# Spectral tower: transform over w in f32, single-copy spills of the transform over y, and PSUM banks dealt anew

### What is the reference?

```python
B, H, W = (16, 64, 64)
WIDTH, LAYERS, M1, M2 = (32, 4, 12, 12)

def spectral_conv(x, w1, w2):
    b, c, h, w = x.shape
    x_ft = jnp.fft.rfft2(x)
    out_ft = jnp.zeros((b, w1.shape[1], h, w // 2 + 1), dtype=x_ft.dtype)
    out_ft = out_ft.at[:, :, :M1, :M2].set(jnp.einsum('bixy,ioxy->boxy', x_ft[:, :, :M1, :M2], w1))
    out_ft = out_ft.at[:, :, -M1:, :M2].set(jnp.einsum('bixy,ioxy->boxy', x_ft[:, :, -M1:, :M2], w2))
    return jnp.fft.irfft2(out_ft, s=(h, w))
h = layer_norm(x @ fc0_w + fc0_b, ln0_g, ln0_b)
h = jnp.transpose(h, (0, 3, 1, 2))
for i in range(LAYERS):
    w1 = w1r[i] + 1j * w1i[i]
    w2 = w2r[i] + 1j * w2i[i]
    x1 = spectral_conv(h, w1, w2)
    x2 = jnp.einsum('bchw,oc->bohw', h, conv_w[i]) + conv_b[i][None, :, None, None]
    h = x1 + x2
    h = jnp.transpose(h, (0, 2, 3, 1))
    h = layer_norm(h, ln_g[i], ln_b[i])
    if i < LAYERS - 1:
        h = gelu(h)
    h = jnp.transpose(h, (0, 3, 1, 2))
h = jnp.transpose(h, (0, 2, 3, 1))
h = gelu(h @ fc1_w + fc1_b)
h = gelu(h @ fc2_w + fc2_b)
h = h @ fc3_w + fc3_b
```

### What does the change do?

The constant of the transform over w and its input `spec_y` become f32, and the transform takes one f32 product per frequency instead of three f16 passes. Each of the four fills of the transform over y is emptied by a single copy, fills 0 and 2 by ScalarE and 1 and 3 by VectorE, at chunks 2 and 3; ScalarE does it between gelu and the copy to f16. Both halves of the variance now gather in bank 6, so each half waits until the one before it is read. The bank so freed, 7, takes the fourth fill of the first inverse transform; the fills 2 and 3 are made together at chunk 6, and the fourth is emptied at the head of chunk 7. The two mixing spills stand next to each other.

```diff
--- before.py
+++ after.py
@@ -88,7 +88,7 @@
     half = np.repeat([1.0, -1.0], 64)
     c["sign"] = np.stack([half, -half, np.full(128, 1.0 / CH), np.ones(128)], 1)
     out = {k: v.astype(np.float32) for k, v in c.items()}
-    for name in ("fwd_y", "fwd_w", "inv_w", "inv_y"):
+    for name in ("fwd_y", "inv_w", "inv_y"):
         out[name] = split16(c[name])
     return {k: np.ascontiguousarray(v) for k, v in out.items()}
 
@@ -113,7 +113,7 @@
 
 
     fwd_y = sb("fwd_y", [128, 2 * 2 * SK], F16)
-    fwd_w = sb("fwd_w", [128, 2 * 2 * RK], F16)
+    fwd_w = sb("fwd_w", [128, 2 * RK], F32)
     inv_w = sb("inv_w", [96, 2 * 4 * SIDE], F16)
     inv_y = sb("inv_y", [SK * QI, 2 * QI * SIDE], F16)
     ident = sb("ident", [128, 128], F32)
@@ -151,7 +151,7 @@
     rows = sb("rows", [128, QCOLS], F32)
     SQ = 2
     squares = sb("squares", [128, SQ * CHUNK], F32)
-    spec_y = sb("spec_y", [128, 2 * CH * 2 * SK], F16)
+    spec_y = sb("spec_y", [128, CH * 2 * SK], F32)
     half_inv = [sb(f"half_inv{n}", [SK * QI, 2 * CH * SIDE], F16) for n in range(2)]
     mixed = sb("mixed", [96, VCOLS], F32)
     spec = sb("spec", [128, MODES * QI], F32)
...
@@ -207,13 +207,14 @@
 
     logit_ps, bias_ps = bank[5], bank[7]
 
-    var_ps = [bank[6][:, 0:VARS], bank[7][:, 0:VARS]]
+    var_ps = bank[6][:, 0:VARS]
+    half_ps = (bank[2], bank[3], bank[2], bank[7])
 
     names = ("first_in norm_in late_in early_step fc0_ready late_step fold_w centered vary_done vary_act vary_dve spec_stored "
              "mixed_loaded tok_stored x_loaded x_high x_split "
              "inv_half_ps inv_half_high inv_half conv_done dev_ready square_ready var_added "
              "var_read rstd_step rstd_ready rstd_stored cls_stored normed gelu_done "
-             "h_high h_ready rows_in fy_done fy_high fy_taken "
+             "h_high h_ready rows_in fy_done fy_act fy_dve "
              "fw_done fw_act fw_dve mix_done mix_act mix_low bias_ps "
              "fc1_done fc1_act fc2_done fc2_act fc3_done logit_taken tok_turned tok_ready")
     s = {n: sem(n) for n in names.split()}
@@ -242,9 +243,9 @@
 
         return half_inv[g % 2][:].rearrange("p (h x e j) -> p h e x j", h=2, x=WQ * 4, e=8)[:, part, 2 * f:2 * f + 2]
 
-    def spec_y_view(part, f):
-
-        return spec_y[:].rearrange("p (h e c k) -> p h c e k", h=2, k=KX, c=CH)[:, part, 8 * f:8 * f + 8]
+    def spec_y_view(f):
+
+        return spec_y[:].rearrange("p (e c k) -> p c e k", k=KX, c=CH)[:, 8 * f:8 * f + 8]
 
     def mix_out(f):
 
@@ -257,6 +258,12 @@
     def has_forward(g):
 
         return 0 <= g < FORWARD
+
+    def takes(g, t):
+        return (TAKE_INVERSE_AT if g <= FORWARD else LAST_TAKE_AT).get(t, ()) if has_inverse(g + 2) else ()
+
+    def first_takes(g, t):
+        return TAKE_INVERSE_FIRST_AT.get(t, ()) if g <= FORWARD and has_inverse(g + 2) else ()
 
     def inverses(g, t, late):
         return (INVERSE_AT if g <= FORWARD else LAST_INVERSE_AT).get((t, late), ()) if has_inverse(g + 2) else ()
@@ -280,9 +287,12 @@
     MIX_AT = {(0, 0): ((1, 0),), (0, 1): ((1, 1),), (1, 0): ((2, 0),), (1, 1): ((2, 1),)}
     FIRST_MIX_AT = NCH - 1
     FORWARD_Y_AT = {(1, 1): 0, (2, 0): 1, (2, 1): 2, (3, 0): 3}
+    TAKE_Y_AT = {2: (0, 1), 3: (2, 3)}
     FORWARD_W_AT = 4
     VARY_AT = {5: 0, 6: 1}
-    INVERSE_AT = {(5, 1): (0,), (6, 0): (1,), (6, 1): (2,), (7, 0): (3,)}
+    INVERSE_AT = {(5, 1): (0,), (6, 0): (1,), (6, 1): (2, 3)}
+    TAKE_INVERSE_AT, LAST_TAKE_AT = {5: (0,), 6: (1, 2)}, {6: (0, 1, 2, 3)}
+    TAKE_INVERSE_FIRST_AT = {7: (3,)}
     LAST_INVERSE_AT = {(6, 0): (0, 1), (6, 1): (2, 3)}
     MIX_BANKS = ((0, 2), (1,))
 
@@ -454,12 +464,12 @@
                     pe.wait_ge(s["mix_low"], len(MIX_BANKS) * FORWARD)
 
                     pe.wait_ge(s["fc2_act"], FC2_BEFORE)
-            if f >= 2:
-
-                pe.wait_ge(s["inv_half"], D_FILLS * gd + f - 1)
+            if f == 2:
+
+                pe.wait_ge(s["inv_half"], D_FILLS * gd + 1)
             mv = mixed[:].bitcast(F16).rearrange("p (o m e) -> p e o m", e=2, o=8)
             for j in range(2):
-                mm = product(inv_ps[f % 2][0:SK * QI, j * 256:(j + 1) * 256],
+                mm = product(half_ps[f][0:SK * QI, j * 256:(j + 1) * 256],
                              lambda e: mv[:, e, 2 * f + j, :],
                              lambda e: inv_w[:, e * 256:(e + 1) * 256])
             mm.then_inc(s["inv_half_ps"], 1)
@@ -471,13 +481,13 @@
                 pe.wait_ge(s["norm_in"], n_loads["norm_in"])
 
             half, n = divmod(t, HALF_NCH)
-            if n == 0 and g > 0:
-                pe.wait_ge(s["var_read"], 2 * g + half - 1)
+            if n == 0 and 2 * g + half > 0:
+                pe.wait_ge(s["var_read"], 2 * g + half)
             for x in range(2):
                 row = x * VAR_ROWS + n * WQ
                 for j in range(4):
                     c = (t % SQ) * CHUNK + j * 2 * VARS + x * VARS
-                    mm = nc.tensor.matmul(var_ps[half][CH * j:CH * (j + 1), :],
+                    mm = nc.tensor.matmul(var_ps[CH * j:CH * (j + 1), :],
                                           mean_sel[:, CH - WQ - row:2 * CH - WQ - row], squares[:, c:c + VARS],
                                           start=(n == 0 and x == 0), stop=(n == HALF_NCH - 1 and x == 1))
             mm.then_inc(s["var_added"], 1)
@@ -527,7 +537,7 @@
                     pe.wait_ge(s["late_in"], n_loads["late_in"])
                 pe.wait_ge(s["rows_in"], 16 * 2 * T_FILLS * (g + 1))
             if f >= 2:
-                pe.wait_ge(s["fy_taken"], A_FILLS * g + f - 1)
+                pe.wait_ge(s[("fy_act", "fy_dve")[f % 2]], 2 * g + 1)
             elif g > 0:
                 pe.wait_ge(s[("vary_act", "vary_dve")[f]], 2 * g)
             rv = rows16.rearrange("p (e w c) -> p e w c", e=2, w=128)
@@ -539,16 +549,16 @@
 
         def forward_w(g):
 
-            pe.wait_ge(s["fy_taken"], A_FILLS * (g + 1))
+            pe.wait_ge(s["fy_act"], 2 * (g + 1))
+            pe.wait_ge(s["fy_dve"], 2 * (g + 1))
             if g > 0:
 
                 pe.wait_ge(s["mix_low"], len(MIX_BANKS) * g)
-            yv = spec_y[:].rearrange("p (e m k) -> p e k m", e=2, k=KX)
+            yv = spec_y[:].rearrange("p (m k) -> p k m", k=KX)
             for f, ks in enumerate(B_SETS):
                 for j, k in enumerate(ks):
-                    mm = product(inv_ps[f][:, j * 2 * RK:(j + 1) * 2 * RK],
-                                 lambda e: yv[:, e, k, :],
-                                 lambda e: fwd_w[:, e * 2 * RK:(e + 1) * 2 * RK])
+                    mm = nc.tensor.matmul(inv_ps[f][:, j * 2 * RK:(j + 1) * 2 * RK], yv[:, k, :], fwd_w[:],
+                                          start=True, stop=True)
                 mm.then_inc(s["fw_done"], 1)
 
         def vary(g, h):
@@ -572,9 +582,6 @@
                 if has_inverse(g + 3):
 
                     pe.wait_ge(s["inv_half"], D_FILLS * (g + 3 - nq + 1) - 1)
-            if (n, half) == (1, 0) and has_inverse(g + 3):
-
-                pe.wait_ge(s["inv_half"], D_FILLS * (g + 3 - nq + 1))
             for k in (range(0, 7), range(7, KX))[half]:
                 for j in range(4):
                     m = (4 * f + j) * KX + k
@@ -707,7 +714,7 @@
 
                 act.wait_ge(s["conv_done"], 8 * (g - 1))
             act.wait_ge(s["inv_half_ps"], D_FILLS * (g - nq) + f + 1)
-            act.activation(half_view(g, 0, f), inv_ps[f % 2][0:SK * QI, :].rearrange(
+            act.activation(half_view(g, 0, f), half_ps[f][0:SK * QI, :].rearrange(
                 "p (e x j) -> p e x j", e=2, x=WQ * 4), ACT.Copy).then_inc(s["inv_half_high"], 1)
 
         def square(g, t):
@@ -719,9 +726,9 @@
                            dev_chunk(g, t), ACT.Square
                            ).then_inc(s["square_ready"], 1)
 
-        def gelu_high(g, t):
-
-            P, i = divmod(g, nq)
+        def gelu(g, t):
+
+            P = g // nq
             if (g, t) == (0, 0):
                 act.wait_ge(s["norm_in"], n_loads["norm_in"])
             act.wait_ge(s["normed"], 8 * g + t + 1)
@@ -729,11 +736,13 @@
             act.activation(chunk, chunk, ACT.Gelu if 1 <= P < LAYERS else ACT.Identity,
                            bias=shift[:, P:P + 1], scale=gain[:, P:P + 1]
                            ).then_inc(s["gelu_done"], 1)
+
+        def high_h(g, t):
             act.wait_ge(s["gelu_done"], 8 * g + t + 1)
-            act.activation(hidden[i][:, t * CHUNK:(t + 1) * CHUNK], chunk, ACT.Copy
+            act.activation(hidden[g % nq][:, t * CHUNK:(t + 1) * CHUNK], dev_chunk(g, t), ACT.Copy
                            ).then_inc(s["h_high"], 1)
 
-        def spec_y_high(g, f):
+        def take_y(g, f):
             if (g, f) == (0, 0):
 
                 act.wait_ge(s["late_step"], LATE_STEPS)
@@ -741,8 +750,8 @@
 
                 act.wait_ge(s["fw_done"], B_FILLS * g)
             act.wait_ge(s["fy_done"], A_FILLS * g + f + 1)
```

(61 more changed lines are left out.)

### What did one profiled run look like?

How to read it: one execution, slowest core, us unless ns; L and a number is a source line. 1 busy time by engine, 2 the same in 40 slices (tenths; PEclk the granted TensorE clock), 3 DMA queues, 4 the chain that set the end, 5 groups by cost and what they waited for, 6 DMA issues and landing times.

```text
span 1183.2 us, 31065 instructions; the slowest of 8 cores (1174.3 to 1183.2 us)
## 1 busy us (share of the span) xinstructions
PE 917.2 (78%) x12953; PEld 592.3 (50%) x12953; DVE 575.4 (49%) x1083; ACT 637.5 (54%) x1118; POOL 496.0 (42%) x737
## 2 busy tenths in 40 slices
PE   5347897887888788888898888888894692975837
PEld 2124565675667566766676663332121352444724
DVE  4345554654556465556654652233103467446357
ACT  2245665664666566556665668788982521532220
POOL 3984367643568543687343532233200610320010
PEclk9556688996989899989888988999986555555558
DMA  6368787668776778876667744544422000000000
GB/s 159 81 122 133 169 155 153 129 119 177 126 172 125 129 142 161 183 147 125 135 121 145 127 119 123 126 105 114 125 49 63 7 1 1 1 1 1 1 0 10
DMA packets 216320, 120.67 MB, mean 102 GB/s; under 512 B 183586, under 2 KB 184914, under 8 KB 216180
## 3 DMA queue, kind: packets, MB, share of 16 engines
q1 hardware_dynamic: 216180, 118.68, 48.7%
HBM read 61.60 MB, written 10.89 MB: 61 GB/s over the span
## 4 chain that ended last, share of the span: by engine, by line
PE 37%; DVE 17%; ACT 17%; issue 9%; POOL 7%; SPq 6%; DMA 6%; ACTq 0%; DVEq 0%; POOLq 0%
PE bank L203 15%; ACT dev L729 4%; SPq L371 4%; ACT rows L786 4%; DVE dev L880 3%; PE bank L619 2%; POOL hidden L1099 2%; DMA scale<-rstd_dram 2%; ACT squares L718 2%; PE bank L1314 2%; DVE half_inv L862 2%; PE bank L581 2%; PE bank L606 2%; PE bank L480 2%; ACT half_inv L710 1%
## 5 line engine op out<-in xcount | busy, mean ns | idle before, releaser
L1099 POOL TENSOR_TENSOR hidden<-dev,hidden 128x512 f16<-128x512 f32 x160 | 189.8, 1186 | 359.0 <-ACT hidden L733 359.0
L729 ACT ACTIVATE dev<-dev,shift,gain 128x512 f32<-128x512 f32 x160 | 130.5, 816 | 220.5 <-DVE dev L880 220.5
L872 DVE TENSOR_SCALAR dev<-bank,bias 128x512 f32<-128x512 f32 x160 | 119.6, 748 | 158.7 <-PE bank L203 158.1
L880 DVE TENSOR_TENSOR dev<-dev,scale 128x512 f32<-128x512 f32 x160 | 129.1, 808 | 125.1 <-DMA scale<-rstd_dram 124.4
L718 ACT ACTIVATE squares<-dev 128x512 f32<-128x512 f32 x160 | 99.4, 621 | 76.4 <-DVE dev L872 75.8
L203 PE MATMUL bank<-inv_y,half_inv 104*128 104x256 f16 x768 | 120.4, 299 | 23.2 <-DVE half_inv L862 23.2
L203 PE MATMUL bank<-fwd_y,rows 128*128 128x52 f16 x1536 | 108.1, 230 | 34.0 <-DVE spec_y L884 20.1
L203 PEld LDWEIGHTS bank<-inv_y,half_inv 104*128 104x128 f16 x768 | 98.7, 149 | 65.9 <-DVE half_inv L862 30.4
L203 PE MATMUL bank<-hidden,conv_w 128*128 128x512 f16 x384 | 120.3, 427 | 1.1 <-issue 1.1
L203 PEld LDWEIGHTS bank<-fwd_y,rows 128*128 128x128 f16 x1536 | 100.8, 167 | 40.8 <-DVE spec_y L884 21.8
L480 PE MATMUL bank<-squares,mean_sel 128*32 128x64 f32 x2560 | 79.3, 249 | 40.0 <-ACT squares L718 37.1
(11 more groups left out here) (264 smaller groups left out, 1545.8 us busy)
## 6 DMA issues: line engine op xcount, KB each, us to landing
scale<-rstd_dram SPq DMA_DIRECT2D x160, 256.0 KB, 3.9
mix_w<-in_mix_w SPq DMA_DIRECT2D x16, 624.0 KB, 6.2
mix_w<-hidden SPq DMA_DIRECT2D x132, 64.0 KB, 2.0
rstd_dram<-rstd SPq DMA_DIRECT2D x160, 32.0 KB
spec_dram<-stage SPq DMA_DIRECT2D x32, 156.0 KB, 3.6
mixed<-spec_dram SPq DMA_DIRECT2D x16, 312.0 KB, 3.3
variants<-hidden SPq DMA_DIRECT2D x60, 64.0 KB, 2.0
rows<-hidden SPq DMA_TRANSPOSE x128
```

Source lines behind the costliest of these rows:

```text
L729: act.activation(chunk, chunk, ACT.Gelu if 1 <= P < LAYERS else ACT.Identity, bias=shift[:, P:P + 1], scale=gain[:, P:P + 1]).then_inc(s[" ...
L872: dve.tensor_scalar(dev_chunk(g, t), conv_bank(g, t)[:], 1 / W_SCALE, bias[:, P:P + 1], ALU.mult, ALU.add).then_inc(s["dev_ready"], 1)
L880: dve.tensor_tensor(d, d, scale[n % SCALES][:], ALU.mult).then_inc(s["normed"], 1)
L1099: pool.tensor_tensor(state[:, QCOLS + t * CHUNK:QCOLS + (t + 1) * CHUNK], dev_chunk(g, t), state[:, t * CHUNK:(t + 1) * CHUNK], ALU.subtra ...
```

### How long did it take before?

| what | value |
|---|---|
| median of 3 runs | 1187.51 us (1186.97 to 1196.31) |
| the profiled execution, its own time | 1185.07 us |
| its span, slowest core (core 2) | 1183.2 us, granted TensorE clock 0.792 |
| spans of the 8 cores | 1174.3 to 1183.2 us, clocks 0.790 to 0.823 |
| busy, share of the span | PE 78%, PEld 50%, DVE 49%, ACT 54%, POOL 42% |
| chain that ended last | PE 37%, DVE 17%, ACT 17%, issue 9%, POOL 7%, SPq 6%, DMA 6% |

### What was expected?

TensorE was taken to set the pace from roughly 95 to 700 us. Gains of 13 + 12 + 22 = 47 us, less 12 us coming back, left 35 us: predicted 1152 us, range 1126 to 1178.

### What happened to the run time?

The edit cost 2.3% of the run time.

The changed kernel took 1214.15 us (median of 4 runs, 1208.58 to 1217.61) against 1187.24 us for the kernel before (median of 4, 1184.89 to 1196.31). The ratio is 1.0229, with a 95% interval of 1.0169 to 1.0288: 27 us slower, where 35 us faster had been forecast. The profiled execution has a span of 1215.8 us on core 7, its slowest.

A forecast was written before the change was run, and what follows sets the result against it.

The forecast's parts named there:

- the price of a record: Transform over w: 26 f32 records at 65 ns take 1.7 us instead of 2.53, saving 0.85 us a slot, 13 us.
- The loss named: Transform over w saves nothing at doubled f32 load cost; chunk 7 and variance wait add 1.5 us each: about 1200 us, chance 0.05.
- Waits for the transform over y: TensorE's 19.3 us wait for the low half: one copy per fill halves the time to release, gaining 12 us.
- Waits for `half_inv`: TensorE's 36.1 us wait: with the fourth fill in its own bank, mixing and next slot find it ready, gaining 22 us.
- What comes back: Fourth fill's copies delay the turned rows' chunk, and the second variance half waits for the first: 12 us lost.
- the terms other than the transform: Waits for the transform over y 12 us and for half_inv 22 us gained, 12 us taken off.
- the premise that failed with the price: From 95 to 700 us TensorE sets the pace: work removed or waits ended shorten the sixteen 38 us slots directly.

### Why was the prediction wrong?

**The main cause.** The f32 weights of the transform over w lie 52 bytes apart in SBUF, and TensorE loads such columns at well under half the rate of adjacent ones. The transform took 6.89 us a slot instead of 2.53, over sixteen slots 70 us more of the busiest engine. With nothing changed but the layout, so that the 128 columns of a load are adjacent, it took 3.10 us (at the full granted clock) and the kernel 1162.18 us instead of 1214.15, 2.1% faster than the kernel before (ratio 0.9793, interval 0.9761 to 0.9825). The old f16 weights lay 26 bytes apart and took 65 ns a record, so nothing in the kernel before showed this cost.

**The step that failed: the price of a record.** The prediction took 65 ns for each of the 26 f32 records, the f16 figure, and checked it against the f32 product of 312 columns (0.69 us). That check allowed far more than 65 ns: two records in 0.69 us leave room for 345 ns each, and the real price, 265 ns, is below that. Nor could it see this load: that product's weights are adjacent, and each record streams 312 columns. Here only 48 columns are streamed and the load is all there is; PEld is busy 6.73 of the 6.89 us. The term was to be minus 13 us and was plus 70 us in product time. Even with adjacent columns a record costs 119 ns (3.10 / 26), so 26 of them take 0.57 us a slot more than 39 f16 passes; the sign was wrong in every layout tried. In the whole kernel that difference was 1162.18 us with the f32 products against 1156.76 us with three f16 passes over one half, with intervals that just overlap.

**What makes the load slow.** With the same products, only the addresses that the loads read were varied (in the adjacent layout also those that the copies write): adjacent 3.10 us a slot, 8 bytes apart 3.25, 16 bytes apart 6.32, 52 bytes apart 6.89. With 8 bytes two columns lie in each aligned 16 bytes, with 16 bytes only one; a step between the two was not run. The Trainium skill, Advanced Engine Details and Errata, section Memory Cachelines, says of SBUF that its lines have 16 bytes, that at least two hits on a line are needed to hide the latency, and that there is a penalty otherwise. These four layouts agree with it. Why 52 bytes cost 0.57 us more than 16, with one column a line in both, stays open.

The f16 loads with 26 bytes between columns do not show the penalty in their rate, 65 ns a record. The Trainium skill, TensorE: Matmul & The Clock Gate, section Weight-path perf modes, says that a load of 128 columns is read in four parallel chunks for every type but f32. By that rule f16 loads should be the quicker ones, and they are: 65 ns a record against 119 for adjacent f32. That the chunks also cover for the 26-byte step is not shown by any run here.

**The loss named, but priced too low.** The prediction gave 5% to a loss, if an f32 weight load cost twice an f16 one and the emptying ahead of chunk 7 and the variance wait each put 1.5 us into every slot. The first part was the right cause at too low a price: a record cost four times as much (265 against 65 ns), and it needed no help from the other two. The sums of that case were off as well. At twice 65 ns the 26 records take 3.4 us, which is 14 us more over the kernel and not "saves nothing", and two times 1.5 us in sixteen slots are 48 us, which by themselves lead to about 1235 us and not 1200.

**Waits for the transform over y (counted 12 us).** They went from 19.3 to 0.7 us. Putting the single copy in place of copy and subtraction, with the f16 passes and the new banks, gave 16 us (1172.71 to 1156.76 us; this run leaves out the low half, which changes the values and not the number of passes). So the size held. The mechanism did not, or not alone: with copy and subtraction kept, on the new banks and moved ahead of the chunk's f16 copy, the wait was down to 0.8 us already. So the wait ended without the single copy; what that copy saved came on top, and no run shows by which path.

**Waits for `half_inv` (counted 22 us).** Banks and order alone, with the old transform, made the kernel 1172.71 us, ratio 0.9889 (0.9851 to 0.9927), which is 15 us. The forecast was that the mixing would find `half_inv` ready. It did not: of the 36.1 us of waits, 15.2 came back just there, in 15 waits, and others grew, for the squares from 5.4 to 21.5 us and at the mixing, with nothing shown that it waited for, from 14.7 to 36.5. Beside the slow products the wait at the mixing was only 4.6 us. The direction held, the size was too high, and the path was in part another, as the clock below shows.

**What comes back (counted 12 us).** The change with f16 passes over one half in place of the f32 products took 1156.76 us, 31 us under the 1188.18 us of the kernel before beside it; the terms other than the transform had been summed to 22. So these parts were, if anything, underrated. That is also why the run with adjacent columns, 1162.18 us, lies inside the forecast range although its transform still costs more than the old one: two errors of opposite sign, and luck.

**Why 70 us of products became 27 us of time.** From the first transform over w to the last, over fifteen slots, the eight cores took 586.3 us before and 615.5 after (medians), 29 us more. TensorE's busy time went from 498.1 to 568.4 us and its idle time from 88.1 to 47.4. Of the 70 us of busy time 65 are the transform itself (15 x 4.36). On the slowest core of each kernel:

```profile
95.20:690.30 595.10, 502.01 (x10100) 385.57 (x10096) 332.36 (x581) 356.47 (x642) 327.43 (x504) 0.88 0.74 144
97.30:720.30 623.00, 571.63 (x9905) 454.75 (x9901) 328.35 (x552) 340.33 (x613) 310.12 (x504) 0.84 0.68 136
```

The figures are the stretch, its length, then TensorE's busy time and records, and near the end the granted clock. So 41 us of idle time paid for more than half of the slow products. This is the premise that failed with the price: work put on TensorE did not lengthen the slots one for one, and a wait ended did not shorten them one for one. The f32 transform and single copies alone, on the old banks, took 1213.41 us, the same as the full change: beside the slow products the new banks gave nothing.

**The clock, which the prediction left out.** The granted clock from 95 to 700 us was 0.88 to 0.90 on the eight cores before and 0.84 to 0.86 after. It was 0.90 to 0.94 with adjacent columns, 0.91 to 0.93 with 8 bytes between them and 0.86 to 0.87 with 16. The traces show where it fell. While the slow transform ran, TensorE streamed 48 columns in each 265 ns, and behind it the same products took nearly twice as long for about 5 us; first the changed kernel, then the same products behind the transform of the kernel before:

```profile
643.00 1.48 PE L203 MATMUL bank<-hidden,conv_w 128*128 128x512 f16 x3
644.27 1.49 PE L203 MATMUL bank<-inv_y,half_inv 104*128 104x256 f16 x6
...
646.27 1.41 PE L572 MATMUL bank<-spec,to_real 128*128 128x312 f32 x2
```

```profile
614.80 0.81 PE L203 MATMUL bank<-hidden,conv_w 128*128 128x512 f16 x3
615.44 0.82 PE L203 MATMUL bank<-inv_y,half_inv 104*128 104x256 f16 x6
...
616.57 0.79 PE L562 MATMUL bank<-spec,to_real 128*128 128x312 f32 x2
```

In the 5 us behind the transform, from the third slot on and on all cores, the granted clock was 0.50 to 0.76 after the change and 1.00 before (0.50 is the level of 1.2 GHz, 1.00 that of 2.4 GHz). Before, the low level sat elsewhere: on the slowest core all nine spells of it between 400 and 640 us begin within about 2 us of the end of a wait of 1.3 to 2.4 us, eight of them for `half_inv` or `spec_y`, though not every such wait is followed by one. The change ended those and put the ones behind the transform in their place. Against the kernel before the two nearly cancel: all products other than the transform kept TensorE busy 460.2 us before and 465.1 after (medians), so about 5 of the 29 us can be put down to the clock. Against the run with adjacent columns, where they took 442.4 us, it is up to 23 of the 52 us that separate the two. The gain of banks and order alone came this way too: TensorE's idle time stayed (88.1 and 85.3 us), and the unchanged products took 448.2 us instead of 460.2. No run changed the clock alone, so these are estimates from traces, and its exact share stays open.

### What carries over to other kernels?

Before a product is moved from f16 to f32, look at how its weights lie in SBUF, and price it by an f32 row with as few streamed columns and the same step between weight columns; the wide product with adjacent weights (312 columns) said nothing of it here. The length of a weight load's record (PEld) is no price either: such records overlap, 192 ns long and 119 ns apart with adjacent columns. If there is no such row, say that the price is open. Where the busiest engine gets work added, its waits shrink by themselves, so the parts of a change don't add up: measure the cheap fix (here two `rearrange` strings) before the change is given up.

### What did the runs show of the hardware?

- TensorE's f32 weight load of 128 columns, with 48 columns streamed, at the full granted clock, by the step between columns: 119 ns a record adjacent (3.10 us for 26), 125 ns at 8 bytes, 243 ns at 16 bytes, 265 ns at 52 bytes. f16 at 26 bytes: 65 ns.
- One f32 product shows as two records of load and product each (26 for 13), and with 48 columns streamed the addresses of the weights alone moved its time from 3.10 to 6.89 us.
- Writes have their own price for the step: the same copy of 416 f32 values from PSUM took 519 ns on ScalarE and 592 on VectorE where values lie next to each other along the frequency, and 880 and 994 ns where each is written 512 bytes from the last.
- The loads 52 bytes apart did not follow the granted clock: the 26 records took 6.89 us in every slot, at a granted clock of 0.50 as at 0.86 (third figure from the end of these rows, each from inside such a stretch). The adjacent ones did: 3.10 us at 1.00 and 5.79 us at 0.50. The 39 f16 records took 2.5 us at either level.

```profile
134.50:141.30 6.80, 6.80 (x31) 6.80 (x28) 1.57 (x5) 2.41 (x5) 4.15 (x11) 0.50 0.84 146
636.30:643.10 6.80, 6.80 (x34) 6.80 (x28) 1.81 (x5) 2.62 (x5) 4.15 (x11) 0.86 0.86 189
```
